# A graph network's first MLP product from bfloat16 parts, and one more picked tile per iteration in layer 0

## What was changed

The first product no longer runs in float32. Attributes and weights are each cut into three bfloat16 parts (a value, the rest, the rest of that); the nine products of part with part stand in 54 rows of one matmul, one pass for each 512 edges. The weights are cut once. The attributes are cut on VectorE, one iteration's at a time (load of 128x192 float32, four operations in unit 4), stored to DRAM in three DMAs, and loaded again as 54 rows, two iterations ahead. Layer 0 now also picks tile 0 of unit 1, in all iterations but its first, which is peeled: 27 gathers, 21 more picked products on TensorE, seven more comparisons (in unit 3) and one more reduction (in unit 7) on VectorE.

```diff
+AC = A6 * U * QE // P
+AR = PIECES * PIECES * A6
...
-def extra(layer):
-
-    return 0 if first_layer(layer) else XT if layer is LAST else 1
+def extra(layer, it):
+
+    if first_layer(layer):
+        return 0 if opening(it) else XF
+    return XT if layer is LAST else 1
 
 
 def rows_landed(layer, it, u):
 
-    if u != XQ or first_layer(layer):
+    if u != XQ:
         return (layer * NIT + it + 1) * (16 * QT)
+    if first_layer(layer):
+        return it * (16 * (QT - XF)) + 16 * QT
+    first = QT + (NIT - 1) * (QT - XF)
     if layer is LAST:
-        return (NIT * (QT + (DEPTH - 1) * (QT - 1)) + (it + 1) * (QT - XT)) * 16
-    return ((layer - 1) * NIT + it + 1) * (16 * (QT - 1)) + NIT * (16 * QT)
+        return (first + (DEPTH - 1) * NIT * (QT - 1) + (it + 1) * (QT - XT)) * 16
+    return ((layer - 1) * NIT + it + 1) * (16 * (QT - 1)) + first * 16
...
+        a6_d = nc.dram_tensor("a6_d", ((NIT + 2) * AR, U * QE), BF16).ap()
         h2_d = nc.dram_tensor("h2_d", (NQ + HQ, P, QE), F32).ap()
 
 
-        w1 = sb("w1", [3 * 32 + A6, KD])
+        w1 = sb("w1", [A6, KD])
+        w1t = sb("w1t", [A6, KD])
+        w1s = sb("w1s", [A6, PIECES, KD], BF16)
+        w1x = sb("w1x", [AR, KD], BF16)
+        a6raw = sb("a6raw", [P, AC])
+        a6t = sb("a6t", [P, AC])
...
 
         idxh = sb("idxh", [P, LH, HT], I32)
-        at6h = sb("at6h", [3 * 32 + A6, LH, QE])
...
         @block.sync
         def _(sp):
 
+            def load_raw(n):
+                sp.dma_start(a6raw[:, :], attr6b[bass.ds(n * P, P), :]).then_inc(s_a6raw, 16)
+
+            def store_parts(n):
+
+                for c in range(PIECES):
+                    to = a6_d[bass.ds(n * AR + c * (PIECES * A6), PIECES * A6), :]
+                    sp.dma_start(to.rearrange("(k a) e -> k (a e)", a=A6).rearrange("k (p c) -> p k c", p=P),
+                                 a6s[:, :, :]).then_inc(s_a6st, 16)
+
+            load_raw(0)
             for rows_of in (slice(0, NB), slice(NB, NIT)):
...
             sp.wait_ge(s_zsrc, 1)
             for m in range(B):
                 sp.dma_start(sums_rows(0, m, NROW), zero[:, :]).then_inc(s_put[m], 16)
+            sp.wait_ge(s_cut6, 4)
+            load_raw(1)
+            store_parts(0)
             for seg in range(NS):
                 sp.wait_ge(s_nodes, seg + 1)
                 sp.dma_start(table_p[:, columns(seg), :], nodes[:, columns(seg), :]).then_inc(s_tab, 16)
+            sp.wait_ge(s_cut6, 8)
+            store_parts(1)
...
+            sp.wait_ge(s_a6st, 16 * PIECES * 2)
...
                 def load_at6(h, n):
-                    for k in range(HQ):
-                        sp.dma_start(at6h[32 * k:32 * k + A6, h, :],
-                                     attr6h[bass.ds((n * HQ + k) * A6, A6), :]).then_inc(s_at6h[h], 16)
+                    sp.dma_start(at6x[:, h, :, :].rearrange("r k e -> r (k e)"),
+                                 a6_d[bass.ds(n * AR, AR), h * (HQ * QE):(h + 1) * (HQ * QE)]).then_inc(s_at6x[h], 16)
...
-                    elif u == 5 and not first_layer(layer):
-                        sp.wait_ge(s_pickx, (layer - 1) * NIT + it + 2)
+                    elif u == 5:
+                        sp.wait_ge(s_pickx, layer * NIT + it + 1)
                         sp.nop(nofuse=True)
                         load_extra_code(it + 2)
                     elif u == 4 and opening(it):
                         sp.wait_ge(s_pick[0], 1)
                         load_code(0, 1)
-                    elif u == 5 and opening(it):
-                        sp.wait_ge(s_pickx, 1)
-                        load_extra_code(1)
...
                     load_idx(h, h)
-                    load_at6(h, h)
+                    load_at6(h, 0)
                 for k in range(2):
                     load_code(1 - k, 0)
-                load_extra_code(0)
+                load_extra_code(1)
...
                         sp.wait_ge(s_hp1, it * U + u + 1)
                         sp.nop(nofuse=True)
-                        load_at6(h, (it + 1) * LH + h)
+                        sp.wait_ge(s_a6st, (it + 2) * (16 * PIECES))
+                        sp.nop(nofuse=True)
+                        load_at6(h, it + 1)
+                    if u == 0:
+                        sp.wait_ge(s_cut6, (it + 2) * 4)
+                        sp.nop(nofuse=True)
+                        load_raw(it + 2)
+                    if u == 5:
+                        sp.wait_ge(s_cut6, (it + 3) * 4)
+                        sp.nop(nofuse=True)
+                        store_parts(it + 2)
                     sp.wait_ge(s_hg2, n + 1)
...
-                        for k in range(extra(layer) if u == XQ else 0, QT):
+                        for k in range(extra(layer, it) if u == XQ else 0, QT):
                             pool.indirect_dma_start(
                                 xj[:, u, k, 0:F], None, table[:, :],
                                 bass.IndirectOffsetOnAxis(
                                     ap=idxh[:, u // HQ, u % HQ * QT + k:u % HQ * QT + k + 1].bitcast(U32), axis=0),
                             ).then_inc(s_xj[u], 16)
-                    with pool.Fori(0, NIT, 1) as it:
+                    for u in pooled(layer):
+                        gathers(0, u)
+                    with pool.Fori(1, NIT, 1) as it:
                         for u in pooled(layer):
                             gathers(it, u)
 
...
+            act.wait_ge(s_w1, 4)
+            for c in range(PIECES):
+                for k in range(PIECES):
+                    row = (c * PIECES + k) * A6
+                    act.dma_start(w1x[row:row + A6, :], w1s[:, c, :]).then_inc(s_w1x, 16)
+            act.wait_ge(s_wt, 16 * 8)
 
             def fast():
...
                 def hidden1(n, u, h, rnd):
-                    pe.wait_ge(s_at6h[h], 16 * HQ * (rnd + 1))
+                    pe.wait_ge(s_at6x[h], 16 * (rnd + 1))
                     pe.wait_ge(s_hg1, n)
-                    k = u % HQ
-                    nc.tensor.matmul(ph1[:, :], w1[32 * k:32 * k + A6, :], at6h[32 * k:32 * k + A6, h, :],
-                                     start=True, stop=True).then_inc(s_hp1, 1)
+                    nc.tensor.matmul(ph1[:, :], w1x[:, :], at6x[:, h, u % HQ, :], start=True, stop=True).then_inc(s_hp1, 1)
 
...
-                        if k == 1 and not first_layer(layer):
-                            pe.wait_ge(s_zmx, (layer - 1) * NIT + it + 1)
+                        if k == 1 and not (first_layer(layer) and opening(it)):
+                            pe.wait_ge(s_zmx, layer * NIT + it)
                         pe.nop(nofuse=True)
...
 
                 def pick_extra(layer, it):
 
-                    pe.wait_ge(s_pickx, (layer - 1) * NIT + it + 1)
+                    pe.wait_ge(s_pickx, layer * NIT + it)
                     pe.wait_ge(s_zm[1], (layer * NIT + it) * 2)
                     pe.nop(nofuse=True)
-                    for t in range(extra(layer)):
+                    for t in range(extra(layer, it)):
                         for j in range(JG):
...
                     half_steps(0, it, u, KD, w3p, True)
-                peeled(pe, first)
+                    pick_next_extra(0, it, u)
+                peeled_ends(pe, first)
                 flush(0, KD, w3p, True)
...
 
+            def cut_attr6(n):
+
+                dve.wait_ge(s_a6raw, n * 16 + 16)
+                nc.vector.tensor_copy(a6s[:, 0, :], a6raw[:, :]).then_inc(s_cut6, 1)
+                dve.wait_ge(s_cut6, n * 4 + 1)
+                nc.vector.tensor_tensor(a6t[:, :], a6raw[:, :], a6s[:, 0, :], ALU.subtract).then_inc(s_cut6, 1)
+                dve.wait_ge(s_cut6, n * 4 + 2)
+                nc.vector.tensor_copy(a6s[:, 1, :], a6t[:, :]).then_inc(s_cut6, 1)
+                dve.wait_ge(s_cut6, n * 4 + 3)
+                nc.vector.tensor_tensor(a6s[:, 2, :], a6t[:, :], a6s[:, 1, :], ALU.subtract).then_inc(s_cut6, 1)
+
+            cut_attr6(0)
+            dve.wait_ge(s_wt, 16 * 8)
+            nc.vector.tensor_copy(w1s[:, 0, :], w1[:, :]).then_inc(s_w1, 1)
+            dve.wait_ge(s_w1, 1)
+            nc.vector.tensor_tensor(w1t[:, :], w1[:, :], w1s[:, 0, :], ALU.subtract).then_inc(s_w1, 1)
+            dve.wait_ge(s_w1, 2)
+            nc.vector.tensor_copy(w1s[:, 1, :], w1t[:, :]).then_inc(s_w1, 1)
+            dve.wait_ge(s_w1, 3)
+            nc.vector.tensor_tensor(w1s[:, 2, :], w1t[:, :], w1s[:, 1, :], ALU.subtract).then_inc(s_w1, 1)
+
             dve.wait_ge(s_x, 16)
             norm(1)
             for seg in range(NS):
                 nc.vector.tensor_scalar(nodes[:, columns(seg), :], nodes[:, columns(seg), :], 0.0, None,
                                         ALU.max).then_inc(s_nodes, 1)
+
+            dve.wait_ge(s_a6st, 16 * PIECES)
+            cut_attr6(1)
 
...
                         dve.wait_ge(s_xj[u], rows_landed(layer, it, u))
-                        if u == XQ and not first_layer(layer):
```

(12 more changed lines are left out.)

## The program it belongs to

```python
def _kernel_net(edge_attr, kW1, kb1, kW2, kb2, kW3, kb3):     # edge_attr: 412500 x 6
    h = gelu(edge_attr @ kW1 + kb1)                           # kW1: 6 x 128   <- the first product
    h = gelu(h @ kW2 + kb2)                                   # kW2: 128 x 128
    return h @ kW3 + kb3

w = _kernel_net(edge_attr, ...).reshape(-1, 16, 16)           # the same in all four layers
for i in range(4):
    msg = einsum('ei,eio->eo', nodes[src], w)
    agg = segment_sum(msg, dst, num_segments=n) * inv_deg
    nodes = gelu(agg + nodes @ root_W[i] + root_b[i])
...
x = x + nodes
msg = einsum('ea,aoi,ei->eo', edge_attr8, weight_matrix, x_j) # the last layer, x_j = h[src]
x = x + relu(segment_sum(msg, dst) + bias)
```

## The kernel as it stood

| | before |
|---|---|
| time, median of 3 runs | 15472.24 us (15470.03 to 15480.13) |
| the profiled execution, its span | 15475.9 us, 15473.1 us |
| PE busy | 15097.3 us (98%) |
| DVE busy | 9605.2 us (62%) |
| POOL busy | 11384.1 us (74%) |
| ACT busy | 3698.7 us (24%) |

### Its profile

How to read it: one execution, slowest core, us unless ns; L and a number is a source line. 1 busy time by engine, 2 the same in 40 slices (tenths; PEclk the granted TensorE clock), 3 DMA queues, 4 the chain that set the end, 5 groups by cost and what they waited for, 6 DMA issues and landing times.

```text
span 15473.1 us, 495733 instructions
## 1 busy us (share of the span) xinstructions
PE 15097.3 (98%) x171989; PEld 13810.3 (89%) x171989; DVE 9605.2 (62%) x28168; ACT 3698.7 (24%) x11155; POOL 11384.1 (74%) x12047
## 2 busy tenths in 40 slices
PE   8999999999999999999999999999999999999998
PEld 6777777777999999999999999999999988888887
DVE  5444444444666666666666666666666666666666
ACT  3333333333111111111111111111111113333332
POOL 6777777776777777767777777677777767777777
PEclk9999999999999999999999999999999999999999
DMA  3222222222434344444444444344343431111111
GB/s 89 70 73 69 71 70 70 71 71 78 92 92 92 92 92 92 92 94 92 92 92 92 92 91 92 95 91 92 92 92 92 92 73 24 24 24 24 25 24 30
DMA packets 1347620, 1163.99 MB, mean 75 GB/s; under 512 B 534324, under 2 KB 921725, under 8 KB 1347185
## 3 DMA queue, kind: packets, MB, share of 16 engines
q1 hardware_dynamic: 961486, 1062.47, 24.2%
q0 software_dynamic: 385056, 99.26, 8.8%
q10 hardware_dynamic: 1000, 1.24, 0.0%
HBM read 928.58 MB, written 233.17 MB: 75 GB/s over the span
## 4 chain that ended last, share of the span: by engine, by line
PE 78%; POOL 9%; issue 6%; DVE 5%; DMA 1%; DVEq 0%; POOLq 0%; ACT 0%; SPq 0%; ACTq 0%
PE pz L1121 22%; PE pm L1035 18%; PE ph L1121 17%; POOL xj L694 9%; PE pz L1134 5%; PE ph L1013 4%; PE ph L1006 4%; PE phalf L1057 3%; PE phalf L1023 3%; DVE pick L1529 1%; PE phalf L1054 1%; DMA xj<-table,idxh 1%; DVE xb L1478 1%; PE phalf L1064 1%; PE phalf L1069 1%
## 5 line engine op out<-in xcount | busy, mean ns | idle before, releaser
L694 POOL DMA_INDIRECT xj<-table,idxh x12019 | 11374.1, 946 | 4060.1 <-issue 3583.4
L1121 PE MATMUL pz<-pieces,pick 128*128 128x224 bf16 x42420 | 4429.9, 260 | 0.0
L1121 PEld LDWEIGHTS pz<-pieces,pick 128*128 128x128 bf16 x42420 | 4007.6, 99 | 404.0 <-issue 335.4
L1121 PE MATMUL ph<-pieces,pick 128*128 128x224 bf16 x33936 | 3552.1, 261 | 0.0
L1035 PE MATMUL pm<-xb,h2e 128*128 128x96 f32 x25856 | 3460.7, 277 | 15.8 <-DVE xb L1478 15.8
L820 ACT COPY mom<-pm 128x384 f32<-128x384 f32 x3232 | 1548.2, 479 | 7991.5 <-PE pm L1035 7942.7
L1035 PEld LDWEIGHTS pm<-xb,h2e 128*128 128x128 f32 x25856 | 3148.6, 192 | 246.7 <-issue 153.2
L1121 PEld LDWEIGHTS ph<-pieces,pick 128*128 128x128 bf16 x33936 | 3234.1, 99 | 88.6 <-issue 18.8
L1478 DVE TENSOR_TENSOR xb<-xj,phot 128x384 f32<-128x384 f32 x4040 | 2206.1, 546 | 653.6 <-DMA xj<-table,idxh 614.3
L1529 DVE TENSOR_SCALAR pick<-code,jbase 128x512 bf16<-128x512 f16 x6377 | 1972.0, 378 | 0.0
L1458 DVE TENSOR_TENSOR z<-ph,b2t 128x512 f32<-128x512 f32 x809 | 557.8, 689 | 1900.7 <-PE ph L1013 1900.7
(11 more groups left out here) (130 smaller groups left out, 8218.4 us busy)
## 6 DMA issues: line engine op xcount, KB each, us to landing
h2e<-h_d SPq DMA_DIRECT2D x2428, 256.0 KB
h_d<-h2e SPq DMA_DIRECT2D x812, 256.0 KB, 2.0
xj<-table,idxh POOLq DMA_INDIRECT x12019
code<-code_d SPq DMA_DIRECT2D x912, 128.0 KB
codex<-code_d SPq DMA_DIRECT2D x406, 64.0 KB
idxh<-in_src_h SPq DMA_DIRECT2D x1012, 8.0 KB
sums_d<-sums SPq DMA_DIRECT2D x1010, 6.4 KB
at6h<-in_attr6h SPq DMA_DIRECT2D x816, 12.0 KB
```

Source lines behind the costliest of these rows:

```text
L694: pool.indirect_dma_start(xj[:, u, k, 0:F], None, table[:, :], bass.IndirectOffsetOnAxis(ap=idxh[:, u // HQ, u % HQ * QT + k:u % HQ * QT + ...
L1121: last = nc.tensor.matmul(pzk[k][t // 2][:, t % 2 * ZW:(t % 2 + 1) * ZW], pick[:, k, j, t * P:(t + 1) * P], pieces[:, j, c, :], start=j == ...
```

## Forecast, written ahead of the run

GpSimd's gathers were taken to bound layer 0: 33.0 us plus 0.6 us of stalls, 33.6 us against 36.2 us. That saves 2.6 us x 100 = 260 us, less some 10 us of preparation: 15,220 us, range 15,150 to 15,330.

## Measured

Change in run time: -1.6%.

The kernel takes 15223.11 us (median of four runs, 15222.65 to 15225.48) where the kernel before took 15471.58 us: ratio 0.9839, 95% interval 0.9827 to 0.9851. It is 248 us faster. The profiled executions' spans are 15221.0 and 15473.1 us.

What follows compares the result with a forecast made beforehand.

Steps and rivals of the forecast that it cites:

- the gathers become the limit: Layer 0 after the change: GpSimd's 27 gathers, 33.0 us an iteration, lie above TensorE's 31.9 us and set the time.
- One gather was sized: GpSimd in layer 0: one gather takes 1.22 us with its issue, so 27 gathers need 33.0 us an iteration.
- the 0.6 us added for stalls: Layer 0: VectorE works in order, so 0.6 us of visible stalls is added, giving 33.6 us an iteration.
- TensorE's sum: TensorE in layer 0: 36.2 us, less 6.4 us for the first product, plus 2.1 us for the picked tile: 31.9 us.
- What the picked tile is worth: Layer 0: the extra picked tile is worth one gather, 1.22 us, because the gathers become the limit.
- 10 us had been estimated: Longer preparation, cutting and placing the weights and storing two rounds of parts, costs some 10 us of the saving.
- The way to the slower side: Layer 0: VectorE stalls on the parts' store and load, 4 us above GpSimd's 33.0 us, about 15,560 us; slower: chance 0.05.

## Review

### Why the time was forecast rightly and its limit was not

The kernel gained 248 us where some 250 us had been forecast (15,220 us forecast, 15,223 us measured). The main cause is as forecast: layer 0 was limited by TensorE (busy for 3531 of 3550 us), and the bfloat16 product takes 8 x 0.73 us an iteration off it, in exchange for one picked tile of 2.02 us. The usual iteration of layer 0 went from 36.19 to 33.79 us. With the bfloat16 product alone the kernel took 15,316 us, and the picked tile brought it from there to 15,223 us.

1. **The step that failed: "the gathers become the limit".** The prediction put GpSimd's 27 gathers (33.0 us) above TensorE's 31.9 us. With one gather less an iteration the kernel took 15,227 us, the same as with 27, and the iteration stayed at 33.80 us; GpSimd only waited longer. The limit after the change is the chain of TensorE, with its waits for VectorE, at 33.79 us. The gathers, at 27 x 1.249 = 33.72 us, lie 0.07 us under it, and so the wrong limit gave nearly the right time. Some of the agreement is luck. One gather was sized as (361.6 + 106.7) / 383 = 1.22 us, which is too low, because the issue time of a gather ahead of which GpSimd also waited is booked on the wait; the 0.6 us added for stalls made up for most of that (33.6 us forecast). And the forecast took the usual iteration before, 36.2 us, for the mean one, 36.73 us; as the mean after is also longer, 34.15 us, the difference is 2.58 us beside the 2.6 us forecast.

2. **What TensorE's sum lacked.** It was 36.2 - 6.4 + 2.1 = 31.9 us. The first product fell from 1.05 to 0.32 us on the chain and not to 0.25 us (5.8 us saved, not 6.4), and the tile costs 2.02 us: 32.4 us. To that come 1.63 us an iteration of waiting for VectorE's spread rows (156.1 us in 96 iterations), of which the kernel before had 0.2 us: 33.8 us, as measured. The prediction allowed 0.6 us for such stalls and booked them on the gathers. The waits lie in units 5 and 6, where TensorE, now faster, reaches its moments before VectorE has worked off its queue: there the cuts (1.3 us), the multiplication and reduction of picked rows (2.8 us) and the spread stand one behind the other. The timeline of one iteration after the change, VectorE's multiplication, reduction and spread, and TensorE's moments that wait for them:

```profile
1424.76 1.15 DVE L1618 TENSOR_TENSOR zm<-pz,hotb 128x448 f32<-128x448 f32 x2
...
1425.95 1.66 DVE L1624 TENSOR_REDUCE xj<-zm 128x64 f32<-128x896 f32 x1
...
1427.91 0.54 DVE L1552 TENSOR_TENSOR xb<-xj,phot 128x384 f32<-128x384 f32 x1
...
1428.51 1.13 PE L1084 MATMUL pm<-xb,h2e 128*128 128x96 f32 x8 [1.36 <-DVE xb L1552]
```

TensorE stands still for 1.36 us there. Without the cuts the kernel took 15,188 us, 35 us less; with one gather less the cuts cost 74 us (15,227 us with them, 15,153 us without), because then the gathers do not take back what is gained. The longer of the two waits stayed without the cuts (1.30 us), so that it lies with the picked rows' multiplication and reduction rather than with the cuts; no run left those out. VectorE is busy for only 60% of layer 0 (300 us of 500) but for 6.63 of the 7 us from 1425 to 1432 us: a mean share did not show this.

3. **What the picked tile is worth depends on what else is done.** With the bfloat16 product alone the kernel took 15,316 us: there the gathers are the limit, at 28 x 1.249 = 34.97 us an iteration, and VectorE waited 615 us for their rows. The tile on top of it saves 93 us, 0.86 us of the mean iteration (1.18 us of the usual one), where the prediction valued it at one gather, 1.22 us. The tile alone, with the float32 product, made the kernel 100 us slower (one run of each kernel). Each part frees the engine that the other one would run into, and after both hardly any slack is left on either.

4. **Two terms that offset each other.** Layer 0 begins 15.0 us later (its first spread at 99.23 instead of 84.25 us), where 10 us had been estimated. Most of it is one wait: VectorE cuts the weights ahead of the normalisation and waits there for all weight loads, of which the last lands at 28.4 us, though x itself had landed 5.7 us after its issue at 0.8 us. First the row of the kernel before, in which the normalisation starts with the landing of x, then the rows of the kernel after:

```profile
15.68 1.78 DVE L1315 TENSOR_REDUCE st<-xs 128x98 f32<-128x1568 f32 x1 [12.39 <-DMA xs<-in_x]
```

```profile
28.43 0.21 DVE L1395 CAST w1s<-w 6x128 bf16<-6x128 f32 x1 [22.23 <-DMA outb<-in_bias]
...
29.45 1.77 DVE L1365 TENSOR_REDUCE st<-xs 128x98 f32<-128x1568 f32 x1
```

The normalisation starts at 29.45 instead of 15.68 us. Against it stands what was not foreseen: iterations with a stretch of low clock usually cost 1.64 instead of 3.24 us extra (21 of 99 such iterations after, 17 before), so the mean iteration fell by 2.58 us and the usual one by 2.40 us: some 17 us. Why the clock fell for a shorter time stays open.

The way to the slower side, in which VectorE stalls on the store and load of the parts, did not come about: in the chain after, the cut follows an issue time of 0.32 us, and no wait for the parts' DMAs is among the waits of layer 0 (130 to 3400 us).

On the product itself, the Trainium skill, "FP8 and Floating Point Precision", section "TensorE Precision Notes", says that true float32 takes four passes through the array. The trace agrees in kind, with a smaller ratio: two records of together 1.05 us on the chain against one of 0.32 us, 3.3 times as much, though the bfloat16 product has 54 rows and the float32 one six.

### What to carry to other kernels

When a saving is large against the distance to the next limit, write down the floor of every engine for one iteration, after the change, and add to the fast engine's floor the places where it meets another engine's queue in order; a share of busy time does not show them. If two floors come out within a few per cent of each other, the time can be forecast nearly as well from either, but the limit cannot be told from them: take a little work from one of them and see which engine's wait grows. And look at what a preparation step waits for when it is put ahead of a long chain: here it waited for loads that it did not need (no run moved it to see what that gives back).

### What the runs showed of the hardware

- The granted clock of TensorE fell to half in 17 stretches of layer 0 in the kernel before (109 us together), although TensorE's matmuls were busy for 3531 of 3550 us there. The iterations that hold one grew by 52 us in all, about half of the time at the lower level; in the kernel after the 21 such iterations grew by 35 us for 72 us. Ahead of the stretch before that begins at 1407 us the matmuls had waited 0.18 us and the weight loads 0.76 and 1.01 us; ahead of the one after that begins at 1463 us the matmuls had waited 1.36 us. Waits like these stand in iterations without a fall too (1.36 us at 1428.51 us). With the picked tile alone (busy for all of 3570 us) the clock did not fall in layer 0, with the bfloat16 product alone (busy 3020 of 3270 us) the granted clock of layer 0 was 0.94 in the mean, and with gather and cuts left out (3143 of 3270 us) it was 1.00 with two long iterations in 99. The busy share alone doesn't order these; what decides stays open. The two levels, 1.2 and 2.4 GHz, are those of the Trainium skill, "TensorE: Matmul & The Clock Gate", section "Part 1: The HAM clock gate (the "warmup" mystery)"; the windows at 0.50 and 1.00 agree.
- A gather's pace did not change with the DMA traffic beside it: 1.249 us from one gather's start to the next one's, with 70 GB/s in layer 0 before and with 103 GB/s after.
